# A GRU inside a larger kernel: the end of its rounds, its input bias and its seeds

## The chip, the cores and the metric

The kernel runs on one core of a Trainium2 chip. The metric is the device time of one execution in microseconds (us). The kernel before takes 2482.76 us, median of three runs (2481.36 to 2496.71). The trace comes from one profiled execution.

## The reference

Input x is 8 sequences of 256 tokens with 512 features in f32; cond is one row of 512 per sequence. Two layers add to x: adaptive norm, attention and a quantised feed-forward, and then a GRU (gated recurrence) over the 256 tokens of every sequence, followed by a mixture of 64 experts. The GRU is what the change touches:

```python
def cell(h, x):                      # h: [8, 512], x: [8, 512]
    gi = x @ W_ih + b_ih             # [8, 1536]: r, z, n
    gh = h @ W_hh + b_hh
    r = sigmoid(i_r + h_r)
    z = sigmoid(i_z + h_z)
    n = tanh(i_n + r * h_n)
    h_new = (1.0 - z) * n + z * h
    return h_new, h_new
_, hs = scan(cell, cond, x over the 256 tokens)
```

hs goes to the router and the experts (top 8 of 64, capacity 256 slots each), and their sum with a shared expert is added to x.

## The kernel before, in words

The kernel is one program in four stages, each a block in which the five engines run their own instruction lists and meet through semaphores: layer 0 (to 649 us of the trace), the recurrence (`gru`, line 708, 650 to 1617 us), the router (to about 1900 us), and the experts.

**The recurrence.** The state is held transposed, 128 partitions by 4 chunks by 8 sequences, in the tile `hx`. It is f32; its upper 16 bits are read in place as a bf16 number (`h_hi`), and a bf16 remainder (`h_lo`) is written into a slot beside it. The recurrent weights are split once into two bf16 tiles `whi` and `wlo`. One step of the 256 runs like this:

- TensorE waits for `hi_ready`, then runs `recur` (line 834) three times: for gate r (16 matmuls whi by h_hi, 16 wlo by h_hi, 16 whi by h_lo), for n (32 matmuls on `h_all`, both halves at once), for z (48). Each of these writes 8 or 32 rows of one of three PSUM banks R, NB, ZB, which held the input's part already, the seed. Those that read the low half wait for `lo_ready`.
- VectorE transposes R, NB and ZB as they come; ScalarE takes sigmoid, tanh, sigmoid; VectorE combines n (scan at line 963) and makes the new state (subtraction at 969, scan at 973), which raises `hi_ready` for the next step; line 977 makes `h_lo`. POOL copies the state to its place in `xT` (986).
- While that chain runs, TensorE puts the next step's seeds into the banks (line 827, one matmul for each bank, and line 832 for the state's bias of n), each as soon as the bank has been transposed. Between the n seed and the z seed it does one input matmul (line 823).

**Input gates, quarter by quarter.** The input's part of the gates is not computed step by step but for chunks of 16 steps at a time. A quarter is one chunk (16 steps by 8 sequences = 128 rows) by 384 columns: one quarter of the 1536. It takes a bias matmul (line 822: `ones`, 128x128, by `bias`, 128x384 with two rows filled, in f32) and four input matmuls in f32, which the profile shows as two TensorE instructions each. In the loop, a **round** is four steps (the body of the innermost loop on TensorE): it does the four input matmuls of one quarter, six quarters ahead, with the bias ahead of the first. At the end of a round TensorE waits until its own last input matmul has written (line 864) and raises `q_done` (line 865); then comes the last seed. ScalarE copies the quarter out of PSUM (`keep_gates`, 897), POOL splits it into three bf16 parts in four operations, one a step (`split_gates`, 994), in one of two buffers `parts`.

**Seeds.** SP's DMA queue stores the parts in a DRAM tensor `gate_seeds` (`put`, 785: one DMA of 288 KB) and fetches them from there in another order (`fetch`, 791: three DMAs of 96 KB), 8 partitions by 16 steps, into `gseed`. That tile lies over the f32 recurrent weights `whh`, so that it can be written only when those have been split (`split_lo` at 4); in the trace its name is whh. `fetch` and `put` are issued in a round's first step; TensorE waits for the fetched seeds in its fourth (line 854).

**Setup.** Ahead of the loop (lines 776 to 783, 869 to 884, 903 to 909, 925 to 952, 1017 to 1028) SP loads the first state, the bias of n and, after the semaphores of the stage before have been cleared and POOL has cleared the tile `bias`, the two bias rows. TensorE computes six quarters; ScalarE casts a quarter of the recurrent weights to bf16 ahead of each of the first four copies of gates, and VectorE subtracts for the low half. POOL stages two chunks of x and splits five quarters. Then TensorE takes the first seeds.

## Time and profile before

| | |
|---|---|
| median of three runs | 2482.76 us |
| profiled execution | 2510.21 us, its span 2508.4 us |
| TensorE busy | 2105.5 us, 84% of the span, 42361 matmul instructions |
| TensorE weight loads | 1398.1 us, 56% |
| VectorE busy | 1362.7 us, 54% |
| ScalarE busy | 790.9 us, 32% |
| POOL busy | 853.2 us, 34% |
| first step of the recurrence | 703.1 us |
| end of the recurrence | 1617.4 us |
| mean granted TensorE clock | 0.922 |

Times of rows are in us from the start of the span. PE is TensorE's matmuls, PEld its weight loads, DVE is VectorE, ACT ScalarE, POOL GpSimd, and SPq the issuing of DMAs on SP's queue. A row of the timeline merges instructions of one kind that stand together ("x16"); the second number is from the start of the first to the end of the last. A matmul's duration holds its way through the array, so the time that it takes of TensorE is the distance between two starts. In square brackets stands the idle time of that engine just before, and what ended it; "issue" is a wait for nothing that the profile shows. Behind the five busy times, a row of stretches has the granted clock, the DMA share and GB/s.

### The profile page before, as it was taken

How to read it: one execution, taken by the hardware profiler on the slowest of the kernel's cores; microseconds unless marked ns; L12 is line 12 of the kernel's file. 1: busy time of each engine (PE TensorE's matmuls, PEld its weight loads, DVE VectorE, ACT ScalarE, POOL GpSimd, SP SyncE). 2: the span in 40 equal slices, each digit the busy share in tenths (PEclk: the TensorE clock that was granted, in tenths of full speed). 3: DMA queues.
4: the chain of work that ended last, by engine and by line, in shares of the span. 5: the costliest groups of instructions: out<-in, count | busy, mean ns of one | idle time of the engine just before them, and what ended most of it. 6: DMA issues, size and time to landing. Idle time of an engine off the chain costs nothing. (4 is left out here: it accounts for less than half of the span.)

```text
span 2508.4 us, 101291 instructions
## 1 busy us (share of the span) xinstructions
PE 2105.5 (84%) x42361; PEld 1398.1 (56%) x42376; DVE 1362.7 (54%) x3509; ACT 790.9 (32%) x1695; POOL 853.2 (34%) x1110
## 2 busy tenths in 40 slices
PE   3999888888579999999999999866529899988986
PEld 2544444444257677777777777644316556656563
DVE  3454555556445556555555555554525655665553
ACT  1222223222112222222222222211115555665554
POOL 1000000000322222222222222255545666676664
PEclk8899999999889999999999999976759988999998
DMA  6000000001122121121212112222237989999996
GB/s 254 3 1 0 0 0 0 0 0 51 24 50 41 42 42 38 43 42 42 42 38 45 39 42 42 63 41 36 45 106 206 247 222 218 236 232 227 227 226 129
DMA packets 100940, 212.12 MB, mean 85 GB/s; under 512 B 17236, under 2 KB 44892, under 8 KB 99269
## 3 DMA queue, kind: packets, MB, share of 16 engines
q1 hardware_dynamic: 65541, 136.22, 20.8%
q0 software_dynamic: 32960, 71.98, 13.9%
q10 hardware_dynamic: 2400, 3.42, 0.4%
q8 instruction: 22, 0.36, 0.1%
q14 instruction: 17, 0.14, 0.0%
HBM read 147.51 MB, written 64.06 MB: 84 GB/s over the span
## 5 line engine op out<-in xcount | busy, mean ns | idle before, releaser
L843 PE MATMUL bank<-whi,hx 128*8 128x128 bf16 (+1 forms) x20480 | 484.7, 222 | 38.5 <-issue 34.4
L843 PEld LDWEIGHTS bank<-whi,hx 128*8 128x8 bf16 (+1 forms) x20480 | 362.5, 114 | 127.0 <-issue 67.4
L843 PE MATMUL bank<-wlo,hx 128*8 128x128 bf16 (+1 forms) x12288 | 310.4, 220 | 0.9 <-issue 0.9
L1464 POOL DMA_INDIRECT out_rows<-y,slot_tok x128 | 235.9, 1843 | 184.4 <-DMA out_rows<-y,slot_tok 83.8
L1509 PE MATMUL bank<-xgT,wgu_hi 128*112 128x256 bf16 (+1 forms) x1536 | 279.9, 284 | 2.2 <-DVE xgT L1633 2.2
L986 POOL COPY xT<-hx 128x32 f32 x256 | 61.5, 240 | 618.2 <-DVE hx L973 618.2
L958 DVE STREAM_TRANSPOSE rT<-bank 128x128 f32<-128x128 f32 x256 | 81.2, 317 | 306.7 <-PE bank L843 306.7
L823 PE MATMUL bank<-w_in,xc 128*128 (+1 forms) x528 | 226.6, 513 | 0.0
L914 ACT ACTIVATE dr<-rT 128x32 f32<-128x32 f32 x256 | 67.8, 265 | 497.0 <-DVE rT L958 497.0
L1509 PE MATMUL bank<-xgT,wgu_lo 128*112 128x256 bf16 (+1 forms) x768 | 216.6, 282 | 0.0
L843 PEld LDWEIGHTS bank<-wlo,hx 128*8 128x8 bf16 (+1 forms) x12288 | 215.0, 95 | 1.2 <-issue 1.2
L1509 PEld LDWEIGHTS bank<-xgT,wgu_hi 128*112 128x112 bf16 (+1 forms) x1536 | 181.5, 124 | 39.3 <-issue 31.3
L1453 POOL DMA_INDIRECT xg<-hs_rows,slot_tok x128 | 171.1, 1336 | 40.4 <-issue 32.9
L1157 POOL DMA_INDIRECT slot_table<-entry,desti x128 | 122.6, 958 | 112.4 <-DVE entry L1317 75.9
L1622 DVE TENSOR_TENSOR wgu_lo<-wgu,wgu_hi 128x1408 bf16<-128x1408 f32 x64 | 104.1, 1626 | 102.4 <-ACT wgu_hi L1548 102.4
L827 PE MATMUL bank<-whh,pick 128*128 (+1 forms) x514 | 116.3, 226 | 39.4 <-DMA whh<-gate_seeds 20.6
L1493 PE MATMUL bank<-identb_e,xg 128*128 128x128 bf16 x1024 | 79.5, 225 | 67.5 <-DMA xg<-hs_rows,slot_tok 67.4
L1580 ACT ACTIVATE y<-bank,xg 128x512 f32<-128x512 f32 x128 | 87.9, 687 | 135.8 <-PE bank L1524 135.7
L435 PE MATMUL bank<-w_in,xnT 128*128 128x512 f32 x256 | 116.4, 614 | 10.3 <-DVE xnT L614 10.3
L690 POOL CAST nmb<-nmax 128x8 bf16<-128x8 f32 x32 | 7.0, 218 | 328.3 <-DVE nmax L640 328.3
L916 ACT ACTIVATE dh<-t 128x32 f32<-128x32 f32 x256 | 66.3, 259 | 165.6 <-DVE t L963 165.6
L827 PEld LDWEIGHTS bank<-whh,pick 128*128 128x128 bf16 x514 | 49.5, 96 | 123.3 <-issue 79.9
(251 smaller groups left out, 3999.9 us busy)
## 6 DMA issues: line engine op xcount, KB each, us to landing
wgu<-in_w_gate_up SPq DMA_DIRECT2D x64, 704.0 KB, 4.8
gate_seeds<-parts SPq DMA_DIRECT2D x69, 288.0 KB, 2.3
whh<-gate_seeds SPq DMA_DIRECT2D x204, 96.0 KB
wdn<-in_w_down SPq DMA_DIRECT2D x64, 224.0 KB, 4.3
wdn<-in_w_down SPq DMA_DIRECT2D x64, 128.0 KB, 5.1
hs_rows<-rows SPq DMA_DIRECT2D x16, 288.0 KB
x<-in_x SPq DMA_DIRECT2D x4, 1024.0 KB, 20.5
out_rows<-x SPq DMA_DIRECT2D x16, 256.0 KB
```

The source lines that it names most:

```text
L435: last = nc.tensor.matmul(S[2 * h + s][:], xnT[:, k, h * P:(h + 1) * P], wqkv[:, k, s * D:(s + 1) * D], start=(k == 0), stop=(k == KC - 1))
L823: return nc.tensor.matmul(into[:, 0:QW], x[:, k, :], wih[:, k, cols], start=False, stop=(k == KC - 1)).then_inc(unit_done, 1)
L827: nc.tensor.matmul(into[:, 0:P], onehot[:].rearrange("p j c -> p (j c)"), gseed[:, bass.ds(at + gate * P, P)], start=True, stop=False)
L843: last = nc.tensor.matmul(into[32 * j:32 * j + hk.shape[1], 0:P], hk, part[:, k, at:at + P], start=False, stop=(a + 1 == len(passes) and k ...
L958: nc.vector.transpose(rT[:].rearrange("p k r -> p (k r)"), R[:, 0:P]).then_inc(rT_done, 1)
L1157: nc.gpsimd.indirect_dma_start(self.table, bass.IndirectOffsetOnAxis(desti[p][:, c:c + 1].bitcast(U32), 0), entry[p][:], None).then_inc(sc ...
L1453: nc.gpsimd.indirect_dma_start(xg[e % RING][h][:], None, self.hs_rows, bass.IndirectOffsetOnAxis(slot_tok[:, u:u + 1].bitcast(U32), 0)).th ...
L1464: nc.gpsimd.indirect_dma_start(self.out, bass.IndirectOffsetOnAxis(slot_tok[:, u:u + 1].bitcast(U32), 0), y[e % 2][h][:], None, compute_op ...
L1493: last = nc.tensor.transpose(XT[h][:, at:at + P], parts[:, part * D + k:(part + 1) * D:KC], identb[:])
L1509: last = nc.tensor.matmul(out, wgu_part[s][j][:, k, cols], xgT[:, i, k, :], start=(k == 0 and (i, j) == PARTS[0]), stop=(k == KC - 1 and ( ...
L1580: nc.scalar.activation(y[r % 2][h][:], DN[h][:], ACT.Copy, scale=xg[r][h][:, bass.ds(e + D, 1)]).then_inc(y_ready, 1)
L1622: nc.vector.tensor_tensor(wgu_part[s][1][:], wgu[s][:], wgu_part[s][0][:], ALU.subtract).then_inc(gu_split, 1)
```

## The change

The changed kernel differs in these points:

- TensorE no longer waits for its last input matmul at the end of a round; `q_done` is gone, and ScalarE waits for `unit_done`, which the matmuls raise themselves.
- The bias is loaded as 24 rows of 128, split on VectorE into three bf16 parts (five chained operations), and sent by six DMAs into six rows of a bf16 tile `bias_row`; the bias matmul is bf16 (`onesb` by `bias_row`). In the setup it stands ahead of the quarter's last input matmul, in the loop ahead of the first.
- The DRAM tensor `gate_seeds` is gone. `hand_out` copies the parts from their SBUF buffer into `gseed` with three DMAs, in a round's fourth step, for the quarter five ahead. There are two semaphores for them, one for each buffer; TensorE waits for both in a round's fourth step, and POOL waits for one before it overwrites a buffer.
- Only the third pass of gate r waits for `lo_ready`.
- The setup is in another order: bias loads ahead of the state's, the clearing of old semaphores behind, VectorE clears the (smaller) bias tile and `bias_row` in place of POOL, ScalarE casts the first two quarters of the weights ahead of the first copy of gates, then one ahead of each of the next two; no hand-out goes before `split_lo` is 4.
- The views of `hx` are written in another way and name the same addresses.

```diff
-        bias = sb("bias", [P, KC * QW])
+        bias = sb("bias", [2 * KC * NG, P])
+        bias_mid = sb("bias_mid", [2 * KC * NG, P])
+        bias_part = sb("bias_part", [2 * KC * NG, 3, P], BF16)
+        bias_row = sb("bias_row", [P, KC * QW], BF16)
+        onesb = sb("onesb_g", [P, P], BF16)
...
             def _(sp):
+                sp.wait_ge(b_step, 1)
+                sp.dma_start(bias[0:KC * NG, :], io["b_ihq"].rearrange("a (m f) -> (a m) f", f=P)).then_inc(ldb, 16)
+                for s in range(KC):
+                    at = (KC + s) * NG
+                    sp.dma_start(bias[at:at + 2, :], io["b_hhq"].rearrange("a (m f) -> (a m) f", f=P)[2 * s:2 * s + 2, :]
+                                 ).then_inc(ldb, 16)
                 sp.dma_start(cond[:], io["condP"].rearrange("(k p) b -> p k b", p=P)).then_inc(ld, 16)
                 sp.dma_start(brow[:], io["b_hn"]).then_inc(ld, 16)
+                sp.wait_ge(b_step, 6)
+                for x in range(3):
+                    for a in range(2):
+                        sp.dma_start(bias_row[2 * x + a:2 * x + a + 1, :], bias_part[a * KC * NG:(a + 1) * KC * NG, x, :]
+                                     ).then_inc(ldc, 16)
                 for spent in self.spent:
                     sp.sem_clear(spent)
...
+                def hand_out(quarter, i, par, j):
                     sp.wait_ge(parts_ready, quarter + 1)
                     sp.sem_inc(sp_turn, 1)
                     for x in range(3):
                         at = 32 * x + B * j
-                        sp.dma_start(gseed[at:at + B, bass.ds(par * (TC * QW), TC * QW)],
-                                     seeds[bass.ds(quarter, 1), x].rearrange("a (b t) n -> (a b) (t n)", t=TC)
-                                     ).then_inc(seeds_ld, 16)
-
+                        sp.dma_start(gseed[at:at + B, bass.ds(par * (TC * QW), TC * QW)], parts[i][:, x, :]).then_inc(seeds_ld[i], 16)
+
+                sp.wait_ge(split_lo, KC)
                 for j in range(AHEAD - 1):
-                    put(j, j % 2)
...
+                    hand_out(j, j % 2, j // KC, j % KC)
...
-                            sp.wait_ge(r_done, i * QS + 1)
+                            sp.wait_ge(r_done, i * QS + QS)
                             sp.sem_inc(sp_turn, 1)
-                            fetch(i + KC, 1 - p, q)
-                            put(i + AHEAD - 1, (q + AHEAD - 1) % 2)
...
+                            hand_out(i + AHEAD - 1, quarter % 2, 1 - p if quarter < 2 * KC else p, quarter % KC)
...
+                def bias_unit(into, slot, first):
+                    nc.tensor.matmul(into[:, 0:QW], onesb[:], bias_row[:, bass.ds(slot * QW, QW)], start=first, stop=False)
...
-                    recur(R, r_done, 0, [(whi, h_hi), (wlo, h_hi), (whi, h_lo_wide)], t)
...
+                    recur(R, r_done, 0, [(whi, h_hi, False), (wlo, h_hi, False), (whi, h_lo_wide, True)], t)
+                    recur(NB, n_done, 2, [(wlo, h_all, False), (whi, h_all, False)], t)
+                    recur(ZB, z_done, 1, [(whi, h_hi, False), (wlo, h_hi, False), (whi, h_lo_wide, False)], t)
                     if s == QS - 1:
-                        pe.wait_ge(seeds_ld, i * 48 + 48 * (KC + 1))
+                        pe.wait_ge(seeds_ld[0], (i + KC) // 2 * 48 + 48)
+                        pe.wait_ge(seeds_ld[1], (i + KC + 1) // 2 * 48)
...
                     if s == 0:
                         pe.wait_ge(xc_ready, i + 1)
                         pe.wait_ge(q_kept, i + AHEAD)
-                    last = input_unit(G[0], xc, slot, s)
-                    if s == QS - 1:
-                        pe.wait_ge(unit_done, (AHEAD + i) * QS + QS)
-                        pe.sem_inc(q_done, 1)
+                        bias_unit(G[0], slot, True)
+                    input_unit(G[0], xc, slot, s, False)
...
                     for k in range(QS):
-                        input_unit(G[quarter % 2], xc0 if quarter < KC else xc, (quarter - AHEAD) % KC, k)
-                    pe.wait_ge(unit_done, quarter * QS + QS)
-                    pe.sem_inc(q_done, 1)
-                pe.wait_ge(c_done, 17)
+                        if k == KC - 1:
+                            pe.wait_ge(ldc, 16 * 6)
+                            bias_unit(G[quarter % 2], (quarter - AHEAD) % KC, False)
+                        input_unit(G[quarter % 2], xc0 if quarter < KC else xc, (quarter - AHEAD) % KC, k, k == 0)
...
-                    act.wait_ge(q_done, quarter + 1)
+                    act.wait_ge(unit_done, quarter * QS + QS)
...
-                    if n < KC:
-                        nc.scalar.copy(whi[:, n, :], whh[:, n, :]).then_inc(split_hi, 1)
+                    for k in {0: (0, 1), 1: (2,), 2: (3,)}.get(n, ()):
+                        nc.scalar.copy(whi[:, k, :], whh[:, k, :]).then_inc(split_hi, 1)
...
-                            pool.wait_ge(parts_out, (quarter - 1) * 16)
+                            pool.wait_ge(seeds_ld[i], rounds * 48)
```

## Rows read from the trace of the kernel before

**Rows 1.** busy time by stretch, in us: start:end, length, PE (TensorE), PEld, DVE, ACT, POOL

```profile
700.00:1000.00 300.00, 277.67 (x11142) 211.85 (x11146) 172.22 (x576) 69.56 (x267) 81.18 (x184) 0.98 0.20 41
```

**Rows 2.** instructions grouped by line and form: busy, mean ns | idle before, by releaser

```profile
L843 PEld LDWEIGHTS bank<-whi,hx 128*32 128x32 bf16 x12288 | 247.4, 128 | 0.8 <-issue 0.8
...
L843 PEld LDWEIGHTS bank<-whi,hx 128*8 128x8 bf16 x8192 | 130.2, 93 | 126.2 <-issue 66.6 <-DVE hx L973 59.6
```

**Rows 3.** timeline, an ordinary step: start, duration, engine, line, operation [idle before]

```profile
1009.45 0.23 PEld L843 LDWEIGHTS bank<-whi,hx 128*8 128x8 bf16 x16 [0.37 <-issue]
...
1011.40 0.10 PEld L827 LDWEIGHTS bank<-whh,pick 128*128 128x128 bf16 x1
...
1011.52 0.22 PE L832 MATMUL bank<-bpart,pick_hn 128*128 128x128 bf16 x1
...
1011.58 0.86 PE L823 MATMUL bank<-w_in,xc 128*128 x2
...
1011.97 0.10 PEld L827 LDWEIGHTS bank<-whh,pick 128*128 128x128 bf16 x1
1012.18 0.29 DVE L973 TENSOR_TENSOR_SCAN hx<-dz,dh 128x64 f32<-128x64 f32 x1
1012.28 0.22 PE L827 MATMUL bank<-whh,pick 128*128 x1
...
1012.53 0.12 PEld L843 LDWEIGHTS bank<-whi,hx 128*8 128x8 bf16 x8 [0.47 <-DVE hx L973]
```

**Rows 4.** timeline, a round's fourth step

```profile
1001.56 0.23 PEld L843 LDWEIGHTS bank<-whi,hx 128*8 128x8 bf16 x16 [0.46 <-DVE hx L973]
...
1003.51 0.10 PEld L827 LDWEIGHTS bank<-whh,pick 128*128 128x128 bf16 x1
...
1004.30 0.29 DVE L973 TENSOR_TENSOR_SCAN hx<-dz,dh 128x64 f32<-128x64 f32 x1
...
1004.96 0.09 PEld L827 LDWEIGHTS bank<-whh,pick 128*128 128x128 bf16 x1 [0.91 <-issue]
...
1005.59 0.12 PEld L843 LDWEIGHTS bank<-whi,hx 128*8 128x8 bf16 x8 [0.54 <-issue]
```

**Rows 5.** timeline, a round's first step

```profile
1007.90 0.30 PEld L822 LDWEIGHTS bank<-bias,ones 128*128 128x128 f32 x2 [0.19 <-issue]
1007.91 0.91 PE L822 MATMUL bank<-bias,ones 128*128 x2
...
1008.33 0.29 DVE L973 TENSOR_TENSOR_SCAN hx<-dz,dh 128x64 f32<-128x64 f32 x1
...
1008.65 0.81 PE L823 MATMUL bank<-w_in,xc 128*128 x2
...
1009.30 0.22 PE L827 MATMUL bank<-whh,pick 128*128 x1
```

**Rows 6.** timeline, the recurrence's setup and first seed

```profile
663.68 0.48 ACT L901 COPY gq<-bank 128x384 f32<-128x384 f32 x1 [10.08 <-PEq L878]
...
673.68 1.76 DVE L949 TENSOR_TENSOR wlo<-whh,whi 128x1536 bf16<-128x1536 f32 x1 [2.74 <-ACT whi L907]
...
682.24 0.96 SPq L796 DMA_DIRECT2D whh<-gate_seeds  x3
...
702.38 0.27 PE L827 MATMUL bank<-whh,pick 128*128 128x128 bf16 x1 [20.61 <-DMA whh<-gate_seeds]
```

**Rows 7.** POOL's operations on the gate parts: ns min/median/max, first and last start

```profile
L1002 POOL CAST parts<-gq x69: 497/507/509, 664.3 to 1602.8; 128x384 bf16<-128x384 f32 x69
...
L1014 POOL TENSOR_TENSOR parts<-gate_rest,parts x69: 909/927/931, 667.9 to 1613.0; 128x384 bf16<-128x384 f32 x69
```

**Rows 8.** issue to landing of the stores: 669 to 703 us, then all

```profile
gate_seeds<-parts SPq DMA_DIRECT2D x5, 288.0 KB, 5.5
...
gate_seeds<-parts SPq DMA_DIRECT2D x69, 288.0 KB, 2.3
```

**Rows 9.** timeline, the last matmuls of the recurrence

```profile
1616.82 0.34 PE L893 MATMUL bank<-bpart,pick_hn 128*128 128x128 bf16 x3 [0.46 <-issue]
```

More of the change, by code:

```diff
@@ L809, in _, with input_unit @@
                             i = (cc * 2 + p) * KC + q
-                            sp.wait_ge(r_done, i * QS + 1)
+                            sp.wait_ge(r_done, i * QS + QS)
                             sp.sem_inc(sp_turn, 1)
-                            fetch(i + KC, 1 - p, q)
-                            put(i + AHEAD - 1, (q + AHEAD - 1) % 2)
-                sp.wait_ge(parts_out, 16 * (NQ + AHEAD - 1))
-                sp.wait_ge(seeds_ld, 48 * (NQ + KC))
+                            quarter = q + AHEAD - 1
+                            hand_out(i + AHEAD - 1, quarter % 2, 1 - p if quarter < 2 * KC else p, quarter % KC)
+                for i in range(2):
+                    sp.wait_ge(seeds_ld[i], 48 * ((NQ + AHEAD - i) // 2))
             @block.tensor
             def _(pe):
-                def input_unit(into, x, slot, k):
-                    cols = bass.ds(slot * QW, QW)
-                    if k == 0:
-                        nc.tensor.matmul(into[:, 0:QW], ones[:], bias[:, cols], start=True, stop=False)
-                    return nc.tensor.matmul(into[:, 0:QW], x[:, k, :], wih[:, k, cols],
-                                            start=False, stop=(k == KC - 1)).then_inc(unit_done, 1)
+                def bias_unit(into, slot, first):
+                    nc.tensor.matmul(into[:, 0:QW], onesb[:], bias_row[:, bass.ds(slot * QW, QW)], start=first, stop=False)
+                def input_unit(into, x, slot, k, first):
+                    nc.tensor.matmul(into[:, 0:QW], x[:, k, :], wih[:, k, bass.ds(slot * QW, QW)],
+                                     start=first, stop=(k == KC - 1)).then_inc(unit_done, 1)
                 def seed(into, gate, onehot, at):
@@ L834, in recur @@
                 def recur(into, done, gate, passes, t):
-                    for a, (part, h) in enumerate(passes):
-                        if h is not h_hi:
+                    for a, (part, h, needs_lo) in enumerate(passes):
+                        if needs_lo:
                             pe.wait_ge(lo_ready, t + 1)
                         for k in range(KC):
+                            hk = h[k] if isinstance(h, list) else h[:, k, :]
+                            rows = B if h is h_hi else 32
                             for j in range(KC):
                                 at = gate * D + j * P
-                                hk = h[k] if h is h_lo_wide else h[:, k, :]
-                                last = nc.tensor.matmul(into[32 * j:32 * j + hk.shape[1], 0:P], hk, part[:, k, at:at + P],
+                                last = nc.tensor.matmul(into[32 * j:32 * j + rows, 0:P], hk, part[:, k, at:at + P],
                                                         start=False, stop=(a + 1 == len(passes) and k == KC - 1))
@@ L992, in stage_x, with split_gates @@
                     ).then_inc(xc_step, 1)
-                def split_gates(quarter, i, a):
+                def split_gates(quarter, i, a, rounds):
                     at = quarter * 3
@@ L1027, in _ @@
                     for a in range(4):
-                        split_gates(quarter, quarter % 2, a)
+                        split_gates(quarter, quarter % 2, a, quarter // 2)
                 with pool.Fori(0, NCH) as c:
```

71 lines of the change are left out of this document (31 added, 40 removed).

## The prediction

> **What bounds the kernel now.** I read the busy time by stage first. The change lives in the recurrence, from 650 us to 1617.4 us of the span; in it TensorE is 93% busy at nearly the full clock [rows 1], but on many small matmuls, so the question is what starts each of the 256 steps. A step's first weight load is of the 8-column form, and the idle time ahead of that form says it: 59.6 us wait for VectorE's new state, which at 0.47 us each [rows 3] is some 128 steps, and 66.6 us are "issue", a wait for nothing outside TensorE [rows 2]. So half the steps are bound by the chain of gates on VectorE and ScalarE, and half by TensorE itself.
>
> The timeline of three steps shows which. A round has four steps. The second and third are alike: first weight load at 1009.45, next step's at 1012.53, that is 3.08 us, released by the VectorE scan that ends at 1012.18+0.29 = 1012.47 [rows 3]. TensorE would have been ready some 0.1 us earlier: the last seed of the step starts at 1012.28 and the shortest distance seen from there to the next step is 0.15 us [rows 3, 5]. The **fourth step** lasts 1005.59-1001.56 = 4.03 us. Its scan ends at 1004.59, which would allow a start at 1004.64; but the last seed's weights are loaded only at 1004.96, after 0.91 us of "issue", and the next step another 0.63 us later [rows 4]. This is the explicit wait for the round's last input matmul, and the loop's turn behind it. The **first step** lasts 1009.45-1005.59 = 3.86 us. State is ready at 1008.62, but the bias matmul in f32 starts at 1007.91 and the input matmul only at 1008.65 [rows 5]. A round is thus 2 x 3.08 + 4.03 + 3.86 = 14.05 us, and 64 of them make 899 of the 914 us from there to the end; the rest I leave as it is (first steps, outer loops' turns).
>
> Ahead of it stands the **setup**: from 650 to the first seed at 702.38, 52 us. It is a chain of seeds through one queue, which starts when the recurrent weights have been split, at 673.68+1.76 = 675.4 (the seeds' place is that of the weights in f32): the queue fetches a quarter (0.96 us of issue for three), stores the next, and waits for that store's landing, 5.5 us, before it fetches again, some 6.9 us a turn. Three turns and the last fetch's landing make the 27 us to 702.38 [rows 6, 8].
>
> **The change, part by part.**
>
> *Fourth step.* The wait for the input matmul and the increment behind it go; ScalarE waits for the matmul's own semaphore. What is late next? The last seed needs the z transpose; in an ordinary step its weights load at 1011.97, 2.52 us into the step. Add the loop's turn of 0.63 us [rows 3, 4]: 3.15 us, just over the 3.08 us of the state. Against that the step gets one wait with a register value more (two seed semaphores instead of one), each value with a division. Such work shows in a row: the two waits with register values ahead of the bias matmul cost 0.19 us of issue [rows 5]. I take 0.15 us for the added one, bounds 0 (the step already hides one such wait: its first seed comes at +1.95 us as in the ordinary step) and 0.45 (four such). So 3.30 us, a gain of 0.73 us; bounds 0.43 and 0.95, the latter if the state sets it.
>
> *First step.* The f32 bias matmul costs 1008.65-1007.91 = 0.74 us. As one bf16 pass over 384 columns it costs three times the 128-column matmul of the state's bias, 1011.58-1011.52 = 0.06 us start to start: 0.17 us [rows 3]. The f32 input matmul (0.70 us from start to the seed behind it) and 0.15 us to the next step follow: 1007.91+0.17+0.70+0.15 = 1008.93, a step of 3.34 us. I take 3.30, since the f32 weights can load beside the bias matmul; gain 0.56 us, bounds 0.41 (the pass at twice its price) and 0.78 (the state sets it).
>
> *Lo waits.* Three of four waits for the low half of the state go. They stand on weight loads of the 32-column form, whose idle time in all 12288 is 0.8 us [rows 2]. What a wait that is met costs inside the loader isn't seen; I take 0.01 us a step, 2 us in all, bounds 0 and 5.
>
> *Loop sum:* 64 x (0.73+0.56) = 82.6 us, and 2. Bounds 64 x (0.43+0.41) = 54 and 64 x (0.95+0.78) + 5 = 116.
>
> *Seeds without DRAM, in the loop.* Nothing gained or lost: a store and a fetch of three become one hand-out of three, issued in the fourth step of a round and needed in the fourth of the next, over 12 us later, where the store lands in 2.3 us [rows 8]. VectorE, POOL and ScalarE do per round what they did. POOL's buffers come free after the hand-out two rounds back. Were that cover gone, it would cost what a landing takes above 13.7 us (rival D).
>
> *Setup.* I lay it out anew from the block's start at 650. The bias comes in by five DMAs (0.3 to 0.4 us of queue each by the fetches of rows 6), landing by about 654.5 (2.3 us, as a store in the loop [rows 8]), passes five chained VectorE operations of some 0.4 us (the small scan of rows 3 takes 0.29), to 656.5, and goes out in six more DMAs, landing by about 661. TensorE has then done three of the first quarter's four input matmuls, and finishes it at about 662, 1 to 2 us earlier than the copy at 663.68 shows for before [rows 6]. The loads of state and bias row stand behind the five DMAs, so ScalarE's casts of the recurrent weights start some 2.5 us later; but the first two now run ahead of the first quarter and the last stands behind the second quarter, no more behind the third: one quarter, some 3.6 us, off the chain. I take the last low half split by 669.6 instead of 675.4, bounds 666 and 673. From here the hand-outs run. Quarter 0 goes at once and lands in about 3 us; bounds 2.3 (store in the loop) and 5.5 (store in setup) [rows 8]. Quarter 1 follows from its own buffer. Quarter 2 may be split when quarter 0 has landed, 672.7; POOL's two casts and two subtractions take 2 x 0.51 + 2 x 0.93 us and gaps, 3.1 us [rows 7]; quarter 3 is split behind it, done at 678.9, landed at 682. The first seed comes at about 682 instead of 702.4; I take a gain of 21 us, bounds 12 (landings of 5.5 us, splits late) and 27. VectorE's clearing of the seeds' last 32 partitions, behind the split, is hidden by these landings, and so are the queue's clears of spent semaphores, moved from ahead of the bias to behind it.
>
> The Trainium skill, "DMA: Bandwidth & Descriptors", section on why a DMA increments its semaphore by 16, says that a transfer runs on the largest number of engines up to 16 that divides both sides' slowest dimensions; 128 partitions into 8 would use 8, half of what the store used, and by that the data part of each landing doubles, about 1 us more, 3 us less gain in setup. The same page's latency section puts most of the fixed cost in the receipt of the target, heaviest for HBM, which would give that back. No row here shows a copy from SBUF to SBUF, and the sum holds neither.
>
> *Tail.* The last hand-out is issued in the last step, about 1.0 us into it, takes about 1 us of queue for three [rows 6] and lands near +5 us; TensorE's last matmuls, at 1617.16 before [rows 9], now end near +3.9, and the stage must wait for both. Cost 1.5 us, bounds 0 and 4.
>
> **Sum.** 82.6+2+21-1.5 = 104 us. The profiled execution took 2510.2 us (span 2508.4) and would take 2406; the median of the runs shown is 27 us lower, 2482.8, and I take the difference as the same there: **2379 us**. Router and experts have no changed line and shift as they are.
>
> **Rivals.**
>
> *A, the loop turn takes the wait's place.* If the register work and the loop's turn cost 0.45 us or more, the fourth step stays above 3.6 us and the first gains its least: loop 54 us, setup 12 to 21, total near 70, 2412 us. For it: the fourth step's 0.63 us turn is bare of any cover once the wait is gone. Against: the first seed shows 0 delay for the one such wait that is there. 0.17.
>
> *B, the state sets all four steps.* 64 x 1.73 = 111 us, setup 24: 135 us, 2348 us. For: weights prefetch. Against: the turn row of 0.63 us. 0.12.
>
> *C, the gain goes elsewhere.* Setup bound by the new bias path and hand-outs, and the loop by a POOL or queue wait of 1 us a round: within 1%, 2460 to 2500. 0.04.
>
> *D, slower: the hand-out lands late.* Place: the fourth step's wait for seeds. Each copy writes 16 rows into each of 8 partitions from 128 partitions, which the old fetch did not. From its issue, 1.0 us into one fourth step, to the wait, 1.9 us into the next, lie 12.8+0.9 = 13.7 us; a landing above that lengthens each round. The kernel is slower than before once a round is 14.05 + 21/64 = 14.4 us, a landing of 15.3 us; at 17 us it is 64 x 2.05 = 131 us with nothing left of the setup's gain, 2614 us. Against: the store of all 288 KB from the same buffer lands in 2.3 us in the loop and 5.5 in the setup [rows 8]. 0.03.
>
> **How the numbers follow.** Forecast (2360 to 2400) 0.64. The range 2345 to 2412 takes in A's and B's times and leaves out C, D and the far ends of A and B, about 0.18. A measurement of this kernel tells 1% from no change. Faster by over 1%: forecast, A and B, 0.93; same 0.04; slower 0.03.
>
> **What would show it.** Fourth and first steps near 3.30 us and the others at 3.08, the idle weight loader released by the state after nearly every step or by an "issue" of under 0.3 us; no row for the bias matmul in f32; the first seed near 682 us; hand-outs landing in 2.5 to 4 us. I am wrong in the fourth step if the first seed of it comes later than 1.95+0.3 us, in the first if the bias matmul's row is longer than 0.2 us start to start, in the setup if TensorE waits for seeds after 690 us.

## The result and the profile after

The changed kernel takes 2408.84 us, median of four runs (2400.13 to 2423.11), beside 2489.74 us of the kernel before on the same occasion: a ratio of 0.9688, 95% interval 0.9652 to 0.9725. By the ratio that is 78 us less (68 to 87) where 104 were forecast; the two medians lie 81 us apart. The kernel is faster, but its time lies above the forecast's own band (2360 to 2400 us) and only 3 us inside the wider range that took in the rivals (2345 to 2412). The forecast of the gain is too large by a third, and the working below finds which terms made it so.

The profiled execution took 2400.13 us (span 2398.4). The page first, the line of instruction counts and the groups of the recurrent matmuls:

```profile
PE 2056.0 (86%) x42291; PEld 1375.7 (57%) x42306; DVE 1364.9 (57%) x3517; ACT 791.8 (33%) x1695; POOL 857.6 (36%) x1109
...
HBM read 127.45 MB, written 43.71 MB: 71 GB/s over the span
...
L843 PEld LDWEIGHTS bank<-whi,hx 128*8 128x8 bf16 (+1 forms) x20480 | 360.3, 114 | 114.1 <-DVE hx L981 113.5
...
L826 PE MATMUL bank<-whh,pick 128*128 (+1 forms) x514 | 115.3, 224 | 16.5 <-DMA whh<-parts 8.6
```

The idle time ahead of the recurrent weights fell by only some 13 us (127 to 114), but its releaser changed: 66.6 us of "issue" are gone [rows 2], and all but two of the waits are put down to the new state. The gain is mostly in what TensorE did meanwhile: its busy time fell by 49 us. The HBM line is 20 MB lower both ways than before, since the seeds no longer pass through DRAM; the third experiment shows that this alone is no gain. The last line shows a new entry, seeds that come from a copy between tiles.

Three stretches (setup, loop, everything behind) share out the time. Columns: window, its length, busy time of each engine, clock, share of DMA engines, GB/s. Before, then after:

```profile
650.00:702.40 52.40, 23.85 (x61) 12.34 (x62) 15.59 (x26) 9.84 (x12) 22.14 (x30) 0.73 0.26 51
702.40:1617.40 915.00, 854.43 (x34439) 652.29 (x34439) 536.34 (x1792) 217.27 (x832) 253.40 (x575) 0.99 0.20 41
1617.40:2508.40 891.00, 689.06 (x4545) 458.50 (x4545) 470.15 (x1080) 392.37 (x529) 534.84 (x397) 0.86 0.71 171
```

```profile
644.50:687.50 43.00, 22.77 (x54) 11.75 (x54) 17.40 (x34) 9.81 (x12) 18.82 (x28) 0.70 0.25 30
687.50:1520.30 832.80, 808.18 (x34375) 631.59 (x34375) 536.67 (x1792) 217.54 (x832) 255.50 (x576) 1.00 0.18 23
1520.30:2398.40 878.10, 692.01 (x4545) 458.82 (x4545) 470.16 (x1080) 392.88 (x529) 540.31 (x397) 0.86 0.73 173
```

The recurrence's own stage is thus 91.5 us shorter. By starts and ends of the timeline it splits in three, and every experiment below is read by the same three: **setup** from the stage's first instruction to the first seed, 52.3 us before and 43.1 after (gain 9.2, forecast 21); **loop** from there to TensorE's last matmul, 914.8 and 827.3 (gain 87.5, forecast 84.6); **tail** from there to the next stage's first DMA, 0.3 and 5.5 (loss 5.2, forecast 1.5). Since neither the start of the stage nor the time behind it is the change's, the stage is the sharpest measure of it; the timed runs carry the rest of the kernel's scatter. The granted clock in the loop is 0.99 before and 1.00 after, and a round's second and third steps last the same 3.08 us in both, so the clock did not make the loop's gain.

A round's four steps, medians over all 64 rounds, from first weight load to first weight load: before 3.86, 3.08, 3.08, 4.02 us; after 3.32, 3.08, 3.08, 3.29 us. The timeline of one round, its first step and then its fourth (start, duration, engine, line, operation):

```profile
999.36 0.23 PEld L843 LDWEIGHTS bank<-whi,hx 128*8 128x8 bf16 x16 [1.03 <-DVE hx L981]
...
1001.67 0.10 PEld L819 LDWEIGHTS bank<-bias_row,onesb_g 128*128 128x128 bf16 x1 [0.19 <-issue]
1001.68 0.33 PE L819 MATMUL bank<-bias_row,onesb_g 128*128 x1
...
1001.85 0.89 PE L822 MATMUL bank<-w_in,xc 128*128 x2
...
1002.11 0.29 DVE L981 TENSOR_TENSOR_SCAN hx<-dz,dh 128x64 f32<-128x64 f32 x1
...
1002.57 0.22 PE L826 MATMUL bank<-whh,pick 128*128 x1
...
1002.72 0.23 PEld L843 LDWEIGHTS bank<-whi,hx 128*8 128x8 bf16 x16 [0.37 <-DVE hx L981]
...
1008.88 0.23 PEld L843 LDWEIGHTS bank<-whi,hx 128*8 128x8 bf16 x16 [0.46 <-DVE hx L981]
...
1011.04 0.10 PEld L826 LDWEIGHTS bank<-whh,pick 128*128 128x128 bf16 x1 [0.29 <-issue]
...
1011.61 0.29 DVE L981 TENSOR_TENSOR_SCAN hx<-dz,dh 128x64 f32<-128x64 f32 x1
...
1011.73 0.10 PEld L826 LDWEIGHTS bank<-whh,pick 128*128 128x128 bf16 x1
...
1012.05 0.22 PE L826 MATMUL bank<-whh,pick 128*128 x1
...
1012.20 0.23 PEld L843 LDWEIGHTS bank<-whi,hx 128*8 128x8 bf16 x16 [0.37 <-DVE hx L981]
```

In the first step the bias matmul starts 0.17 us ahead of the input matmul, where it was 0.74 [rows 5]. In both steps the releaser named is the state, but read the times: the scan had ended 0.32 and 0.30 us before the next step began, and the last seed had started 0.15 us before it, the shortest distance in these rows. These two steps are still set by TensorE's own order of work; the row's "<-DVE hx" names the last semaphore, not what was late. In a middle step the scan ends 0.06 us before [rows 3]. My sign "released by the state" was therefore no proof of what it was to show.

The setup and the tail of the changed kernel:

```profile
654.54 0.50 PE L819 MATMUL bank<-bias_row,onesb_g 128*128 128x384 bf16 x1 [4.68 <-DMA bias_row<-bias_part]
...
661.67 1.87 DVE L957 TENSOR_TENSOR wlo<-whh,whi 128x1536 bf16<-128x1536 f32 x1 [1.55 <-ACT whi L907]
...
663.66 24.32 SPq L800 DMA_DIRECT2D whh<-parts  x15
...
671.71 0.50 POOL L1010 CAST parts<-gq 128x384 bf16<-128x384 f32 x1 [5.73 <-issue]
...
687.55 0.27 PE L826 MATMUL bank<-whh,pick 128*128 128x128 bf16 x1 [8.64 <-DMA whh<-parts]
...
1512.68 2.19 SPq L800 DMA_DIRECT2D whh<-parts  x3
...
1514.49 0.34 PE L893 MATMUL bank<-bpart,pick_hn 128*128 128x128 bf16 x3
...
1520.32 0.41 SPq L1117 DMA_DIRECT2D wr<-in_routerT  x1
```

The last low half is split 19.1 us into the stage (forecast 19.6), so the sum up to there was right. The first hand-out is issued at 663.66, and POOL gets its buffer back at 671.71: **8 us**, where I had put 3. The second, issued while the first was still under way, is slower still, and the chain runs through it:

```profile
666.08 0.64 SPq L800 DMA_DIRECT2D whh<-parts  x1
...
676.55 0.50 POOL L1010 CAST parts<-gq 128x384 bf16<-128x384 f32 x1 [1.69 <-issue]
...
679.79 0.63 SPq L800 DMA_DIRECT2D whh<-parts  x1
```

Its buffer comes back after 10.5 us, POOL splits quarter 3 into it in 3.2 us, and the hand-out of quarter 3 takes 7.8 us from its issue to the first seed at 687.55. In the loop, where each hand-out is alone on the queue, the semaphores' updates put the landing 7.2 to 7.3 us (median) after the issue. The last hand-out is issued at 1512.68, and the stage waits for it until 1520.3.

### The profile page after: what moved, and what is told of

Its sections match the earlier page's. It is cut to its first block and busy times, and to the rows that moved or that the text cites. A ratio compares the mean times of both kernels' runs of the same rounds, so it can differ in the third digit from the quotient of the medians.

```text
span 2398.4 us, 100564 instructions
## 1 busy us (share of the span) xinstructions
PE 2056.0 (86%) x42291; PEld 1375.7 (57%) x42306; DVE 1364.9 (57%) x3517; ACT 791.8 (33%) x1695; POOL 857.6 (36%) x1109
## 5 line engine op out<-in xcount | busy, mean ns | idle before, releaser
L822 PE MATMUL bank<-w_in,xc 128*128 (+1 forms) x528 | 231.8, 522 | 5.8 <-ACT gq L901 5.8
L966 DVE STREAM_TRANSPOSE rT<-bank 128x128 f32<-128x128 f32 x256 | 81.2, 317 | 219.6 <-PE bank L843 219.6
L639 DVE TENSOR_REDUCE nmax<-bank 128x2 f32<-128x512 f32 x128 | 79.5, 684 | 68.1 <-PE bank L364 68.1
```

The costliest lines, as they stand in the source:

```text
L822: nc.tensor.matmul(into[:, 0:QW], x[:, k, :], wih[:, k, bass.ds(slot * QW, QW)], start=first, stop=(k == KC - 1)).then_inc(unit_done, 1)
L966: nc.vector.transpose(rT[:].rearrange("p k r -> p (k r)"), R[:, 0:P]).then_inc(rT_done, 1)
```

## Experiments

Each is read by the table, in us; steps are medians, first and fourth of a round (the middle ones were 3.08 in all). The ratio is to the kernel before, with its 95% interval.

| | ratio | setup | loop | tail | stage | first, fourth step |
|---|---|---|---|---|---|---|
| before | 1 | 52.3 | 914.8 | 0.3 | 967.4 | 3.86, 4.02 |
| after | 0.9688 (0.9652 to 0.9725) | 43.1 | 827.3 | 5.5 | 875.9 | 3.32, 3.29 |
| e1_wait_alone | 0.9762 (0.9736 to 0.9787) | 50.4 | 853.6 | 0.7 | 904.6 | 3.85, 3.13 |
| e2_bias_f32 | 0.9803 (0.9778 to 0.9828) | 46.2 | 862.1 | 5.5 | 913.8 | 3.85, 3.29 |
| e3_dram_seeds | 0.9630 (0.9602 to 0.9658) | 47.1 | 821.3 | 0.6 | 869.0 | 3.33, 3.14 |
| e4_order | one run, 2405.57 us | 43.3 | 828.4 | 5.6 | 877.2 | 3.32, 3.29 |
| e5_after_again | 0.9667 (0.9630 to 0.9703) | 42.2 | 828.4 | 5.6 | 876.1 | 3.32, 3.29 |
| e6_tail | 0.9654 (0.9619 to 0.9689) | 43.0 | 828.5 | 0.6 | 872.1 | 3.32, 3.29 |
| e7_chunk | 0.9568 (0.9531 to 0.9605) | 37.6 | 819.7 | 0.6 | 857.9 | 3.33, 3.14 |
| e8_first_part | one run, 2394.81 us | 33.4 | 828.8 | 5.8 | 868.0 | 3.32, 3.29 |
| e9_one_by_one | one run, 2441.66 us | 58.1 | 829.4 | 9.4 | 896.9 | 3.32, 3.29 |
| e10_lo_waits | 0.9700 (0.9655 to 0.9744) | 43.6 | 829.4 | 5.4 | 878.4 | 3.32, 3.29 |

**The wait alone.** The kernel before, with TensorE's wait for its last input matmul taken out, in the loop and in the setup:

```diff
-                    last = input_unit(G[0], xc, slot, s)
-                    if s == QS - 1:
-                        pe.wait_ge(unit_done, (AHEAD + i) * QS + QS)
-                        pe.sem_inc(q_done, 1)
+                    input_unit(G[0], xc, slot, s)
...
-                    act.wait_ge(q_done, quarter + 1)
+                    act.wait_ge(unit_done, quarter * QS + QS)
```

> The kernel before, with only TensorE's wait for its last input matmul at a round's end (and in the setup) taken out; ScalarE waits for the matmul's own semaphore. Theory (the steps add up): the fourth step falls from 4.02 us to 3.15 to 3.3 us, the first stays at 3.86, setup and tail stay: 46 to 56 us less, ratio to before 0.978 to 0.982. Rival (the two long steps hide one another, the gain of one appears only with the other): the fourth step stays above 3.6, ratio 0.989 or more.

The loop gives 61.2 of the 87.5 us, and the fourth step comes to 3.13 us, 0.16 below that of the whole change. The first step is untouched. So the wait is the largest part, and rival A, in which the loop's turn takes its place, is out: 3.13 is 0.05 us above a middle step. The whole gain is a little more than expected (0.9762 against 0.978 to 0.982): the recurrence's very first step fell too (7.90 to 5.06 us), and so did setup (52.3 to 50.4), which had the same wait after each quarter.

**The bias in f32 again.** The changed kernel, the three parts of the bias kept and multiplied as f32:

```diff
-        bias_part = sb("bias_part", [2 * KC * NG, 3, P], BF16)
-        bias_row = sb("bias_row", [P, KC * QW], BF16)
-        onesb = sb("onesb_g", [P, P], BF16)
+        bias_part = sb("bias_part", [2 * KC * NG, 3, P])
+        bias_row = sb("bias_row", [P, KC * QW])
+        onesb = sb("onesb_g", [P, P])
```

> The changed kernel with the bias matmul back in f32 (tiles of ones, bias row and bias parts in f32, same order of work). Theory: the first step of a round goes from 3.32 us back to about 3.86, all else as in the changed kernel: 34 us more than that, ratio to before 0.981 to 0.984. Rival (the bias matmul was hidden once the wait is gone): first step under 3.5 us, ratio under 0.974.

The first step is back at 3.85 us, the fourth stays; the ratio, 0.9803, is just under the 0.981 to 0.984 that were expected. Its rows show the place:

```profile
1010.45 0.91 PE L819 MATMUL bank<-bias_row,onesb_g 128*128 x2
...
1011.20 0.81 PE L822 MATMUL bank<-w_in,xc 128*128 x2
...
1011.99 0.23 PEld L843 LDWEIGHTS bank<-whi,hx 128*8 128x8 bf16 x16 [0.37 <-issue]
```

The type of one matmul in 64 rounds is worth 64 x 0.53 = 34 us of loop (862.1 - 827.3 = 34.8) and 3 us of setup.

**Seeds through DRAM again.** The changed kernel with the store and the fetches of before, their one semaphore for TensorE included:

```diff
-                        sp.dma_start(gseed[at:at + B, bass.ds(par * (TC * QW), TC * QW)], parts[i][:, x, :]).then_inc(seeds_ld[i], 16)
...
+                    sp.dma_start(seeds[bass.ds(quarter, 1)].rearrange("a x p n -> p (a x) n"), parts[i][:]
+                                 ).then_inc(parts_out, 16)
...
+                        sp.dma_start(gseed[at:at + B, bass.ds(par * (TC * QW), TC * QW)],
+                                     seeds[bass.ds(quarter, 1), x].rearrange("a (b t) n -> (a b) (t n)", t=TC)
+                                     ).then_inc(seeds_ld, 16)
...
-                        pe.wait_ge(seeds_ld[0], (i + KC) // 2 * 48 + 48)
-                        pe.wait_ge(seeds_ld[1], (i + KC + 1) // 2 * 48)
+                        pe.wait_ge(seeds_ld, i * 48 + 48 * (KC + 1))
```

> The changed kernel with the seeds handed through DRAM as before (one store, three fetches, in a round's first step; one semaphore for the fetches). Theory (handing from tile to tile is worth next to nothing: its copies land late, so the setup gains little by them and the tail loses 5 us): first seed 45 to 52 us into the stage instead of 43, fourth step 3.15 to 3.3 us, stage end within 1 us of TensorE's end; ratio to before 0.966 to 0.974. Rival (the setup's 21 us that were forecast come from the direct copies): first seed over 52 us into the stage, ratio over 0.975.

The direct hand-over wins 4.0 us of setup, and loses 6.0 in the loop and 4.9 in the tail: by the stage this kernel is 6.9 us faster than the whole change. Its ratio is better than the 0.966 to 0.974 expected. The intervals of the two ratios overlap slightly, so the timed runs agree in sign only. In TensorE's list the one difference is the two waits with register values against one, and the fourth step is 3.29 against 3.14 us: 64 x 0.155 = 10 us. The loops differ by 6.0; the other 4 us come back in steps that the medians don't hold, and which ones is not worked out. The fourth step here and in the change, from the step's start: first seed's weights at +1.95 and +2.16, last seed's at +2.62 and +2.85, next step at +3.14 and +3.32. The added wait shows up at the first seed and is carried to the end. (The two steps are single ones; the median of the change's fourth steps is 3.29.)

```profile
1013.64 0.23 PEld L855 LDWEIGHTS bank<-whi,hx 128*8 128x8 bf16 x16 [0.47 <-DVE hx L991]
...
1015.59 0.10 PEld L838 LDWEIGHTS bank<-whh,pick 128*128 128x128 bf16 x1
...
1016.26 0.10 PEld L838 LDWEIGHTS bank<-whh,pick 128*128 128x128 bf16 x1
...
1016.78 0.23 PEld L855 LDWEIGHTS bank<-whi,hx 128*8 128x8 bf16 x16 [0.42 <-DVE hx L991]
```

**Why a hand-out takes 8 us.** It is three copies of 96 KB, issued 0.7 to 0.8 us apart on one queue. In the trace's records of single packets, each copy has 128 of 768 bytes and 8 small ones that raise the semaphore, so it ran on 8 of the 16 engines. Those of the first copy took 36 ns (median), those of the second and third about 120, and about 145 ns once the rate had gone flat. The rate shows it too, here from 663.6 to 671.6 us in 40 slices of 0.2 us:

```profile
GB/s 0 0 0 0 0 0 0 65 81 180 165 39 92 163 58 54 54 46 50 46 50 58 50 46 46 61 73 96 54 50 46 54 42 61 61 96 62 58 54 46
```

Peaks of 160 to 180 GB/s while one copy is under way (the first, and the start of the second), then a flat 50 once more are in flight. Two things could be slow: these parts and their partitions, or copies that follow another. The next kernel hands out the parts in reverse order:

```diff
-                    for x in range(3):
+                    for x in (2, 1, 0):
```

> The changed kernel with the three copies of a hand-out issued in the order third, second, first part. In the changed kernel the first copy's packets of 768 B take 36 ns each and those of the second and third about 140 ns. Theory (position): the first issued is quick and the others slow, whatever part they carry, and the first seed stays at 43 us into the stage. Rival (place: the partitions written, 0 to 31 against 32 to 95, or the offset read): the first issued takes 140 ns a packet and the last issued 36.

```profile
GB/s 0 0 0 0 0 83 135 172 46 142 92 58 74 77 55 52 55 46 52 46 49 46 55 55 43 55 61 86 68 55 49 52 55 83 77 52 49 55 46 52
```

The copy issued first was fast again, now with the third part (135 and 172 GB/s in its slices of 0.25 us, mostly 46 to 60 later on), and setup is 43.3 us. The place in memory is out.

**The change again, timed together with the three kernels that follow.** No edit.

> The changed kernel, unaltered, beside the next runs on one chip. The recurrence's own stage is 91.5 us shorter than before in the profiles, the whole was 78 us (interval 68 to 87) in the runs. Theory (the stage's gain is the kernel's gain, the rest is spread between runs): ratio 0.962 to 0.966. Rival (a stage outside the change gives some 12 us back): ratio 0.967 to 0.971 again.

2401.39 us, ratio 0.9667: the interval (74 to 92 us gained) just holds the stage's 91.5, but the ratio lies between the two ranges of the expectation and decides for neither. Setup 42.2, tail 5.6.

**The tail.** The last five hand-outs carry quarters that no step uses; here they are not issued, and SyncE raises their semaphores instead (the last two chunks' rounds are written out for that):

```diff
+                    if isinstance(i, int) and i + AHEAD - 1 >= NQ:
+                        sp.wait_ge(parts_ready, i + AHEAD)
+                        sp.sem_inc(seeds_ld[quarter % 2], 48)
+                    else:
                         hand_out(i + AHEAD - 1, quarter % 2, 1 - p if quarter < 2 * KC else p, quarter % KC)
...
```

> The changed kernel without the hand-outs of the five quarters that no step reads (the last ones of the loop; the queue raises their semaphores itself). Theory (the stage ends when the last hand-out has landed, 5.5 us after TensorE's last matmul): the stage ends within 1 us of it, and the kernel is 4.5 to 5 us faster than the changed one. Rival (the stage's end is bound by something else, or the next stage by its own loads): under 1.5 us.

The tail is 0.6 us instead of 5.6: the stage did wait for copies of data that nobody reads. The timed ratios (0.9654 and 0.9667) can't tell 5 us.

**The whole chunk at once.** The kernel with seeds through DRAM; in setup SyncE issues four stores without waiting for a landing between them, then three fetches bring all four quarters, and each buffer has its own semaphore:

```diff
-        self.seeds = nc.dram_tensor("gate_seeds", [T // QS + AHEAD, 3, P, QW], BF16, kind="Internal").ap()
+        self.seeds = nc.dram_tensor("gate_seeds", [3, T // QS + AHEAD, P, QW], BF16, kind="Internal").ap()
...
+                for j in range(KC):
+                    put(j, j % 2)
+                sp.wait_ge(split_lo, KC)
+                for i in range(2):
+                    sp.wait_ge(parts_out[i], KC // 2 * 16)
+                for x in range(3):
+                    sp.dma_start(gseed[32 * x:32 * x + 32, 0:TC * QW],
+                                 seeds[x, 0:KC].rearrange("a (b t) n -> (a b) (t n)", t=TC)).then_inc(seeds_ld, 16)
+                sp.sem_inc(seeds_ld, 48 * KC - 48)
```

> The changed kernel with seeds through DRAM as in the run that did so before, but in the setup four quarters are stored first and then fetched with three DMAs of a whole chunk each (32 partitions at once, 12 KB pieces) instead of twelve of 8 partitions. Theory (the setup is bound by moving seeds into 8 partitions at a time): first seed 36 to 39 us into the stage instead of 47 us there and 43 in the changed kernel; ratio to before 0.957 to 0.961. Rival (it is bound by POOL's splits and the stores behind one another): first seed 42 us or later, ratio over 0.962.

```profile
672.62 11.04 SPq L799 DMA_DIRECT2D gate_seeds<-parts  x4
685.66 1.29 SPq L817 DMA_DIRECT2D whh<-gate_seeds  x3
...
692.96 0.27 PE L843 MATMUL bank<-whh,pick 128*128 128x128 bf16 x1 [10.89 <-DMA whh<-gate_seeds]
```

Setup is 37.6 us: the four stores follow one another from 672.62 on, and 1.1 MB of seeds come in 7.3 us in one go. At 2380.15 us (ratio 0.9568) this **beats both kernels**: the stage is 18 us shorter than that of the change, 5.5 in setup, 7.6 in the loop (mostly the one wait of the kernel before) and 4.9 in the tail. Against the kernel that goes through DRAM piece by piece, setup is 9.5 us shorter (47.1 to 37.6), so the way through DRAM was not what cost the time there. Two things were altered at once, though: no wait for a landing after each piece, and fetches into 32 partitions in place of 8. No run tells them apart.

**One copy instead of three, in setup.** Only the first part of each of the five setup hand-outs is copied (the other two parts of the seeds of the first quarters are left out, and VectorE clears their partitions); the semaphores are raised as if they were:

```diff
-                    hand_out(j, j % 2, j // KC, j % KC)
...
+                    sp.sem_inc(seeds_ld[j % 2], 32)
+                    sp.dma_start(gseed[at:at + B, bass.ds(par * (TC * QW), TC * QW)], parts[j % 2][:, 0, :]).then_inc(seeds_ld[j % 2], 16)
```

> The changed kernel with the setup's five hand-outs copying only the first of three parts, the others' partitions filled with zeros by VectorE and their counts raised by the queue; so the first 20 steps use gates rounded to bf16. Theory (the term that was mis-sized is the landing, 8 us a hand-out against the 3 taken): landing about 3 us after issue, first seed 34 to 37 us into the stage instead of 43.1. Rival (POOL's splits or the casts of the weights bind the setup): first seed at 41 us or later.

```profile
668.75 14.99 SPq L809 DMA_DIRECT2D whh<-parts  x5
...
672.74 0.50 POOL L1016 CAST parts<-gq 128x384 bf16<-128x384 f32 x1 [1.73 <-issue]
...
682.97 0.22 PE L831 MATMUL bank<-whh,pick 128*128 128x128 bf16 x1 [5.11 <-DMA whh<-parts]
```

One copy alone is through in 4.0 us, from its issue at 668.75 to POOL's next operation on the buffer at 672.74 (the semaphore had its last update at 672.59), and the first seed comes 33.4 us into the stage, 1.4 from the 32.0 that the prediction wanted. So the layout of setup was right but for one number, the landing. All of the 9.7 us between this and the change are the second and third copies, their issue included.

**The copies one after another.**

The one edit is in `hand_out`; the rest of it only counts the rounds:

```diff
                     for x in range(3):
                         at = 32 * x + B * j
+                        if x:
+                            sp.wait_ge(seeds_ld[i], rounds * 48 + 16 * x)
+                            sp.sem_inc(sp_turn, 1)
...
```

> The change, with one thing else: SyncE issues the second copy of a hand-out only when the first has landed, and the third only when the second has. Theory 1, the copies disturb each other: each alone moves its 96 KB at the rate of the first copy (packets of 36 ns), and costs a landing of some 2 to 2.7 us. Then a hand-out takes 6 to 8 us as before, the first seed stays within 3 us of the 43.1 us into the stage that the change has, and the moved rate shows peaks of over 100 GB/s with pauses instead of a steady 50 GB/s. Theory 2, copies after the first are slow by themselves (packets of about 145 ns, alone too): a hand-out takes 2.5 + 2 x 4.5, some 11 us, the first seed comes at 49 to 54 us, and there are two stretches of 50 GB/s in each hand-out. In the loop neither shows, unless a hand-out takes over 13 us.

The first seed comes 58.1 us into the stage, later than both theories said. The issues show how long a copy takes alone:

```profile
671.90 36.11 SPq L803 DMA_DIRECT2D whh<-parts  x13
...
675.74 0.66 SPq L803 DMA_DIRECT2D whh<-parts  x1
...
679.46 0.64 SPq L803 DMA_DIRECT2D whh<-parts  x1
```

The second copy of the first hand-out is issued 3.84 us after the first, and the third 3.72 us after that, each as soon as the one before has landed. A hand-out thus takes 11 to 12 us, which is the number of theory 2. Its reason is not: over the hand-outs of setup the busy share of the DMA engines and the rate are, after (23.5 us) and here (38.5 us):

```profile
664.00:687.50 23.50, 9.10 (x23) 4.35 (x21) 5.18 (x1) 1.92 (x4) 10.21 (x15) 0.73 0.45 52
```

```profile
672.00:710.50 38.50, 9.17 (x23) 4.35 (x22) 5.18 (x1) 1.91 (x4) 10.43 (x15) 0.64 0.16 34
```

and the rate over the same hand-outs, 40 slices of 1 us:

```profile
GB/s 0 0 94 20 0 0 98 0 0 23 110 64 0 0 0 98 0 0 18 111 68 0 0 0 98 0 0 6 110 74 6 0 0 98 0 0 10 112 74 1
```

For each GB/s moved the engines were busy 0.45/52 = 0.0087 of the time in the change and 0.16/34 = 0.0047 here: by itself each copy is quick, in bursts with pauses, as theory 1 has it. The packets of the second and third are 36 ns too wherever nothing else is in flight. Yet it brings nothing, because a copy alone still needs 3.6 to 3.8 us from issue to landing, more than the 2 to 2.7 that theory 1 had put, and three of them in a row take 11 us where three together take 7 to 8. The waits also let only the last copy of one hand-out overlap with the next, so that POOL's buffers come back 9.1 us apart; this I had overlooked. **Copies in flight together slow each other, and it is still better to have them together.** In the loop the landing of 11.2 us (median) is hidden, as the 13.7 us of cover in rival D allow: the fourth step stays at 3.29 us. So that step's 0.15 us above the kernels with one wait is no late landing either.

**The waits for the low half back.**

```diff
-                    recur(NB, n_done, 2, [(wlo, h_all, False), (whi, h_all, False)], t)
-                    recur(ZB, z_done, 1, [(whi, h_hi, False), (wlo, h_hi, False), (whi, h_lo_wide, False)], t)
+                    recur(NB, n_done, 2, [(wlo, h_all, True), (whi, h_all, True)], t)
+                    recur(ZB, z_done, 1, [(whi, h_hi, False), (wlo, h_hi, False), (whi, h_lo_wide, True)], t)
```

> The change, with the three waits of a step for the low half of the state put back where they were; everything else stays. If a met wait on the loader costs nothing, steps of 3.32, 3.08, 3.08 and 3.29 us and the change's time of 2401 to 2409 us. If one costs 0.05 us or more, the two middle steps would come to 3.2 us where TensorE sets them, and the kernel would be 256 x 0.1 = 26 us longer. My forecast had 2 us for all of them, which the timed rounds can't tell from nothing but the steps' medians can (0.01 us a step).

All four steps are those of the change to 0.002 us. 768 met waits on the weight loader cost nothing that can be seen. The absolute time, 2431.92, is higher together with that of the kernel before timed beside it (2505.92), and its runs had a lower granted clock (0.909 to 0.925) than those of the change (0.918 to 0.929 in its two series); the ratio is that of the change within its interval.

## Why the prediction was right or wrong

**Fourth step: right, 3.29 for 3.30.** The sum 3.15 + 0.15 also holds in its two parts: with one wait on a register value the step is 3.13 to 3.14, and the second adds 0.155. Its inner split was off by 0.1 us each way: the last seed's weights load at +2.62 rather than +2.52 in the one-wait kernel, and what lies behind them is 0.52, not 0.63. The 0.63 us of turn had been read from a step that had just been held by the wait, which may be why; that is argued, not shown.

**First step: right, 3.32 for 3.30** (the working's 3.34). Each term stands in the rows above: 0.17 for the bias pass, 0.72 for the input pass, 0.15 to the next step.

**Lo waits: 2 us forecast, 0 measured,** within the bounds.

**Loop: 87.5 for 84.6.** The steps' medians make 64 x (0.733 + 0.535) = 81.2; the rest is what I had left as it was: the recurrence's very first step fell from 7.90 to 4.66 us, and the fourth steps with an outer loop's turn from 4.48 to 3.62 (medians). These steps outside the sum thus made up for what the medians fell short of 84.6, so that part of the agreement is luck. Rival B (all steps set by the state) is refuted by the two scans above, rival A by the first experiment.

**Setup: wrong, 9.2 for 21.** The failed step is "Quarter 0 goes at once and lands in about 3 us; bounds 2.3 and 5.5". It landed in 8, outside both bounds. I took the store's landing for the copies' although the prediction itself said that no row shows such a copy, and priced three copies as one. The chain from last split to first seed took 24.0 us instead of 12.4, which is all but 0.2 us of the 11.8 that setup missed: 2.5 us to the issue of the second hand-out, 10.5 until its buffer was back (it ran beside the first, and the forecast had priced that at nothing), 3.2 for POOL's split, 7.8 for the hand-out of quarter 3. With one copy in place of three the same layout gave 33.4 us for 32.0, so the mechanism laid out was right and the landing was the term that was mis-sized. The trace of before gave no price for it, but three landings in a row at the 3 us that I took for one, 9 us, would have been the honest upper end. The page of the Trainium skill that I cited ("DMA: Bandwidth & Descriptors", on why a DMA increments its semaphore by 16) agrees with the trace in its rule: by the packet records the copies did run on 8 engines. A copy alone landed 3.6 to 3.8 us after its issue, above the 3 that I had taken; whether the halved engines are the difference, no run tells. The larger part was the loss among copies in flight together. Nothing in the runs shows the saving in receipts that its latency section let one hope for.

The sign that I had named for setup, seeds still awaited after 690 us, did not fire, since the first seed came at 687.55: it was a time of the span, and the stage began 5.6 us earlier in this trace (644.46 for 650.05). Counted from the stage's start it would have. The sign of the landing, 2.5 to 4 us, did show the miss.

**Tail: wrong, 5.2 for 1.5,** beyond the bound of 4, by the same number: I let the last hand-out land 4 us after its issue, and the next stage's first DMA went out 1520.3 - 1512.7 = 7.6 us after it.

**Seeds in the loop: "nothing gained or lost" holds for the DMAs,** whose landing of 7.3 us, even 11.2, is covered. The semaphores' price had been put under the fourth step. As a whole the direct hand-over, with its two semaphores, is a loss of about 7 us by the stage, which the forecast, with 21 us of setup booked to the reordering and the hand-over together, would have called a gain.

**The rest.** Of the 26 us by which the gain fell short (104 for 78), 12.6 are these terms (11.8 + 3.7 - 2.9). The other 13 lie outside the recurrence. (Against the forecast time, 2379 us, the miss is 30 us: these 12.6, 7 because the median of before rose from 2482.76 to 2489.74 with its fourth run, and some 10 outside.) No line changed there; engines' busy times in that stretch agree to 1% in the windows above, and its profiled length ranged from 1521 to 1551 us over the twelve kernels, 1541 before and 1522.5 after. I had subtracted the 27 us by which the profiled execution of before stood above its median as if they were the same in every kernel; that of the change stood 9 us below its median. What the record does show is what this scatter goes with: within each kernel the longer runs are mostly those with the lower granted clock. The change took 2400.13 us at a mean of 0.927 and 2423.11 at 0.918, and the stretch behind the recurrence 870.9 us at 0.87 in e6_tail and 895.7 at 0.85 in e10_lo_waits, with the same code. It is not all of it, since before and after that stretch took 891.0 and 878.1 us at 0.86 both. Whether the other stages really run some microseconds longer when the recurrence is shorter stays open. The medians, less the 1.8 us outside the span and less the stage, give 1520.5 us before and 1531.1 after; timed together with the chunk kernel's 1520.4 they are 1517.5 and 1523.5.

## What to carry to other kernels

Price a new transfer by itself: if no row has its shape, source and number in flight, the upper bound is their landings one after another, not that of the nearest single store. Where TensorE's own order sets the step, what stands between its last dependency and the next step counted in full: once in four steps, one f32 operand cost 34 us over 64 rounds and one wait on a computed value up to 10, while 768 waits on the weight loader that were already met cost nothing that could be seen. And where a chain waits for a landing after each piece, fewer and larger pieces through DRAM can beat a direct copy that skips DRAM, as they did here.

## What the hardware showed unasked

Copies from tile to tile with 768-byte packets slowed each other about threefold: 160 to 180 GB/s for the first alone, about 50 GB/s with more in flight (two in a loop's hand-out, up to five in setup), packets of 36 and 145 ns; why, no run here tells. A single one of 96 KB needed 3.6 to 3.8 us from issue to landing when nothing else was in flight. The issue of the six small copies of the bias row cost SyncE 4.74 us, 0.79 each, twice what the fetches of [rows 6] had led me to assume, and a copy of the hand-out 0.63 to 0.76. The releaser in a row named the state where the state had been there 0.3 us earlier.
